# A graph network on one core: eight unit transposes and four sums per turn in another order on TensorE, GpSimd's bias behind the seams, one wait moved, the last norms interleaved

### What is the reference?

```python
def layer_norm(x, g, b): ...
# layer 0: GATv2 attention over 40000 edges (sorted by dst), 1250 nodes, 512 features, 8 heads
h  = layer_norm(x, ln1_g, ln1_b)
xl = h @ Wl; xr = h @ Wr
e  = einsum(leaky_relu(xl[src] + xr[dst], 0.2), att)      # one score per edge and head
ex = exp(e - segment_max(e, dst)[dst])
out = segment_sum(ex / segment_sum(ex, dst)[dst] * xl[src], dst) + gat_bias
x1 = x + out
x1 = x1 + gelu(layer_norm(x1, ln2_g, ln2_b) @ W1 + b1) @ W2 + b2
x  = plain_norm(x + x1)                                   # rows, no scale
# layer 1
msg  = relu(x[src] + edge_attr @ W_e + b_e)
h    = (1 + eps) * x + segment_sum(msg, dst)
h    = silu(batch_norm(h @ V1 + c1)) @ V2 + c2            # 512 -> 1024 -> 512
out  = plain_norm(x + silu(batch_norm(h)))
```

### What was edited?

In the attention loop PE does units 5, 6 and 7 and then the sums of all four lanes in a row; ACT takes unit 7 directly after 5 and 6, ahead of `keep_window` and the `stage_rows` of lanes 1 to 3. POOL waits for `seam_ready` before it adds the first bias, adds four, waits for `den_ready`, and then does bias and `nrm` of tiles 4 to 9 in turns. DVE's wait for `acc2_in` goes from the first `project_rows` to the first `add_window`. In the last norms the `shift` of group k follows the statistics of group k + 1.

```diff
@@ gpsimd
-            for t in range(NT):
+            pool.wait_ge(S["seam_ready"], 1)
+
+            def add_bias(t):
                 g.tensor_tensor(x_sb[:, t, :], x_sb[:, t, :], gb_bc[:], ALU.add).then_inc(S["xg_ready"], 1)
+
+            for t in range(EARLY):
+                add_bias(t)
             pool.wait_ge(S["den_ready"], 1)
             for t in range(EARLY, NT):
+                add_bias(t)
                 ws = slice(2 * t, 2 * t + 2)
                 g.tensor_tensor(nrm[:, ws, :].rearrange("p w (h c) -> p w h c", c=C),
...
@@ scalar
                 if z:
                     leaky(i, 5)
                     leaky(i, 6)
+                    leaky(i, 7)
                 if i > 1:
                     for j in range(LANES):
                         keep_window(i - 2, j)
                 if more:
                     stage_rows(i + 1, 1)
-                if z:
-                    leaky(i, 7)
-                if more:
                     stage_rows(i + 1, 2)
                     stage_rows(i + 1, 3)
@@ vector
                 if G:
                     dve.wait_ge(S["acc2_done"], G)
+                else:
+                    dve.wait_ge(S["acc2_in"], 12 * 16)
...
-            dve.wait_ge(S["acc2_in"], 12 * 16)
...
-            for k in range(3):
+            def last_stats(k):
...
-                inverse_roots(rstd[:, at], mv[:, at, 1], LN_EPS)
+                v.tensor_scalar(rstd[:, at], mv[:, at, 1], LN_EPS, None, ALU.add).then_inc(S["var_ready"], 1)
+
+            def last_shift(k):
+                roots[0] += 1
+                dve.wait_ge(S["root_ready"], roots[0])
+                at = slice(4 * k, min(NT, 4 * k + 4))
                 v.scalar_tensor_tensor(shift[:, at], mv[:, at, 0], -1.0, rstd[:, at], ALU.mult, ALU.mult).then_inc(S["norm_ready"], 1)
+            last_stats(0)
+            last_stats(1)
+            last_shift(0)
+            last_stats(2)
+            last_shift(1)
+            last_shift(2)
+            dve.wait_ge(S["norm_ready"], 3)
@@ tensor
                 if z:
                     sums_of_rows(i, 5)
                     sums_of_rows(i, 6)
-                if i:
-                    sum_by_dst(i - 1, 0)
-                    sum_by_dst(i - 1, 1)
-                if z:
                     sums_of_rows(i, 7)
                 if i:
-                    sum_by_dst(i - 1, 2)
-                    sum_by_dst(i - 1, 3)
+                    for j in range(LANES):
+                        sum_by_dst(i - 1, j)
                 if z:
                     scores(i, 1)
```

### Where does the old version spend its time?

The page is one execution under the profiler, slowest core; times in us unless marked ns, Lnnn a source line. Parts: engine busy times, 40 slices in busy tenths (PEclk is TensorE's granted clock), DMA queues, the critical chain, the costliest instruction groups (busy, mean ns, idle before and its releaser), DMA issues.

```text
span 1648.3 us, 31430 instructions
## 1 busy us (share of the span) xinstructions
PE 1515.9 (92%) x9848; PEld 908.8 (55%) x9848; DVE 1033.6 (63%) x2044; ACT 826.9 (50%) x1803; POOL 801.1 (49%) x778
## 2 busy tenths in 40 slices
PE   4986999999999999969999999799999999999995
PEld 2444776677767767634444465455555555555553
DVE  4433888888888878883100033678888888883215
ACT  1314777667767767623201001566767767763312
POOL 3106777777777767450000000677777777760000
PEclk9987999999999999979999999899999999999997
DMA  9637777777777767451000004788888888870001
GB/s 312 203 92 224 218 215 214 203 224 219 205 221 228 216 199 211 140 202 64 0 1 0 0 0 121 231 245 260 249 249 248 238 236 238 236 221 1 0 0 62
DMA packets 153011, 273.86 MB, mean 166 GB/s; under 512 B 66106, under 2 KB 93138, under 8 KB 152144
## 3 DMA queue, kind: packets, MB, share of 16 engines
q0 software_dynamic: 56864, 188.89, 38.7%
q1 hardware_dynamic: 95632, 82.49, 17.2%
q10 hardware_dynamic: 352, 0.48, 0.1%
HBM read 255.55 MB, written 18.92 MB: 167 GB/s over the span
## 4 chain that ended last, share of the span: by engine, by line
PE 67%; DMA 16%; DVE 9%; issue 4%; POOL 2%; ACT 1%; SPq 1%; DVEq 0%; POOLq 0%; ACTq 0%
DMA rows<-x_tab,src_idx 11%; PE ps L1471 10%; PE ps L1569 8%; PE ps L1585 7%; PE ps L1437 5%; PE ps L1418 5%; PE ps L1604 5%; PE ps L1614 5%; PE ps L1426 4%; PE ps L1672 4%; PE ps L1652 4%; DVE gat L1072 3%; PE ps L1405 3%; PE ps L1594 2%; DVE rows L1224 1%
## 5 line engine op out<-in xcount | busy, mean ns | idle before, releaser
L509 POOL DMA_INDIRECT gat<-xl_tab,src_idx x352 | 410.3, 1166 | 221.0 <-issue 84.6
L548 POOL DMA_INDIRECT rows<-x_tab,src_idx x352 | 335.2, 952 | 114.4 <-issue 55.8
L1224 DVE TENSOR_TENSOR rows<-rows,ps 128x512 f32<-128x512 f32 x352 | 241.2, 685 | 83.8 <-DMA rows<-x_tab,src_idx 59.0
L741 ACT ACTIVATE rows<-rows 128x512 f32<-128x512 f32 x352 | 222.4, 632 | 115.3 <-DVE rows L1224 113.5
L627 ACT ACTIVATE zr<-ps 128x512 f32<-128x512 f32 x352 | 204.7, 594 | 101.3 <-PE ps L1426 100.8
L1072 DVE TENSOR_TENSOR gat<-gat 128x1024 f32<-128x1024 f32 x176 | 203.8, 1220 | 43.0 <-ACT gat L637 41.1
L1614 PE MATMUL ps<-rows,onehot 128*64 128x256 f32 x1408 | 197.8, 397 | 14.1 <-ACT rows L741 8.3
L1418 PE MATMUL ps<-ident_r,gat_r 128*128 128x128 f32 x1408 | 173.6, 246 | 22.9 <-DMA gat<-xl_tab,src_idx 22.7
L1471 PE MATMUL ps<-gat,onehot 128*64 128x260 f32 x1408 | 183.0, 395 | 10.8 <-DVE gat L1072 10.8
L1418 PEld LDWEIGHTS ps<-ident_r,gat_r 128*128 128x128 f32 x1408 | 148.7, 144 | 52.5 <-issue 42.4
L1426 PE MATMUL ps<-ot,xr_now 128*128 128x256 f32 x704 | 167.8, 320 | 0.0
(11 more groups left out here) (282 smaller groups left out, 2081.4 us busy)
## 6 DMA issues: line engine op xcount, KB each, us to landing
rel_all<-rel_tab SPq DMA_DIRECT2D x176, 128.0 KB
ea_g<-ea_pad SPq DMA_DIRECT2D x176, 64.0 KB
ea_pad<-in_edge_attr_dram SPq DMA_DIRECT2D x1, 10000.0 KB, 34.2
gat<-xl_tab,src_idx POOLq DMA_INDIRECT x352, 4.1
rows<-x_tab,src_idx POOLq DMA_INDIRECT x352, 3.9
W_sb<-in_L_gnn_W_dram SPq DMA_DIRECT2D x4, 1024.0 KB, 13.4
W_sb<-in_L_gnn_W_dram SPq DMA_DIRECT2D x16, 256.0 KB, 4.9
pen<-pen_tab SPq DMA_DIRECT2D x176, 8.0 KB
```

What stands on the lines that cost most here:

```text
L509: g.indirect_dma_start(out=gat[:, ring_of(i, u), :], out_offset=None, in_=xl_tab[:, :], in_offset=bass.IndirectOffsetOnAxis(ap=src_idx[:, ...
L548: g.indirect_dma_start(out=rows2[:, t % RING, :], out_offset=None, in_=x2_tab[:, :], in_offset=bass.IndirectOffsetOnAxis(ap=src_idx[:, t:t ...
L741: a.activation(rows2[:, t % RING, :], rows2[:, t % RING, :], ACT.Relu).then_inc(S["m2_ready"], 1)
L1224: v.tensor_tensor(rows2[:, t % RING, :], rows2[:, t % RING, :], ps[:, pr_bank[t % 4], :], ALU.add).then_inc(S["t_ready"], 1)
```

### How fast was the old version?

| Stretch (us) | What | Length | PE busy | DVE busy | POOL busy | PE clock granted |
|---|---|---|---|---|---|---|
| 0 to 148 | tables, first projections | 148.0 | 104.50 | 61.57 | 37.33 | 0.88 |
| 148 to 699 | attention loop | 551.0 | 534.49 | 468.27 | 393.37 | 0.99 |
| 699 to 744 | seams, norms | 45.0 | 28.73 | 38.22 | 21.86 | 0.73 |
| 744 to 1027 | feed-forward | 283.0 | 282.37 | 45.89 | 3.56 | 1.00 |
| 1027 to 1041 | turn to layer 1 | 14.0 | 4.34 | 4.41 | 5.83 | 0.71 |
| 1041 to 1485 | layer 1's edges | 444.0 | 416.56 | 362.46 | 329.90 | 0.99 |
| 1485 to 1632 | layer 1's matmuls | 147.0 | 142.99 | 44.51 | 6.51 | 0.99 |
| 1632 to 1648.3 | last norms and stores | 16.3 | 1.92 | 8.28 | 2.72 | 0.50 |

### What did the forecast say?

The attention loop was taken as bound by a loop of dependences, no engine always busy. Terms -16.8, +4, -4.3, -0.3, -0.3 sum to -17.7 us from 1650.2: 1632.5, forecast as median 1634, range 1626 to 1647.

### What happened to the run time?

Change in run time: -1.3%.

The changed kernel takes 1634.06 us (median of 4 runs, 1626.01 to 1637.01) against 1653.63 of the kernel before (1650.7 to 1660.62): a ratio of 0.9868, 95% interval 0.982 to 0.9916. The forecast was 1634. The profiled execution has a span of 1630.4 us against 1648.3, 17.9 us less, where the sum of the terms said 17.7.

| Stretch | before | after | difference | forecast |
|---|---|---|---|---|
| start to the first scores(1) | 144.35 | 143.26 | -1.1 | 0 |
| 43 turns, as if all were undisturbed | 540.94 (12.58) | 527.61 (12.27) | -13.3 | -16.8 |
| the rest of the 43 turns (long turns) | 12.31 | 6.30 | -6.0 | +4 |
| last scores(1) to the first feed-forward matmul | 46.28 | 44.03 | -2.3 | -4.3 |
| feed-forward | 283.6 | 285.6 | +2.0 | 0 |

The account below looks back on a forecast made before the run.

Parts of the forecast that it names:

- The loop as a chain of dependences: Attention loop: `scores(i, 1)` starts 0.39 us earlier a turn, over 43 turns -16.8 us.
- The price in the transfers: Attention loop: earlier `rel_all` loads delay the last gather; one more stall and short ones, +4 us (0 to 17).
- rival (a): Attention loop: the gather becomes the brake, 12 of the 16.8 us gone; 1642 us, 1647 if all is; chance 0.18.
- The seams: Behind the attention loop: chain -7.1, rescale +1.0, norms +1.8, sum -4.3 us (-7.1 to -2.6).
- The chain: Seams: seven `seam_t` instructions no longer slowed by POOL's additions, 1.02 us each, -7.1 us.
- The first rescale: Seams: DVE's first rescale meets the fourth bias and waits at most one addition's worth, +1.0 us.
- The twelve instructions: Seams: POOL's twelve instructions behind `den_ready` slow DVE's root and norms, 0 to +3.5 us, middle +1.8.
- The two-port case of the prediction: Seams: if norms are slowed, as in the two-port mode only, the seams give 2.6 us, otherwise 6.1.
- The moved wait: Layer 1's first gathers: the seventh no longer waits 0.57 us for a `project_rows`, -0.3 us (0 to -0.6).
- The last norms: End of kernel: waits for POOL's root go under other groups' statistics, ACT's first rows start later; -0.3 us (+0.5 to -1.1).
- the loop followed: Opposite of the rival that DVE or POOL holds the turn at 12.5 us, only the seams left: 1647 us, chance 0.13.
- no clock fell inside it: Opposite of the rival that gather waits drop PE's clock, 3 us a turn: 1660 to 1672 us, chance 0.07.

Follow-up runs that it names:

- late_fourth: Changed kernel with one more small DVE copy between the third and the fourth multiplication of each turn: 1641.64 us (ratio 0.9923).
- seam_bias: Kernel before with only GpSimd's new order behind the attention loop: 1648.86 us (ratio 0.9972).
- ends: Kernel before with only the moved wait for `acc2_in` and the new order of the last norms: 1653.99 us (ratio 0.9996).
- loop_order: Kernel before with only the new orders of TensorE and ScalarE in the attention loop: 1638.36 us (ratio 0.9899).
- pe_only: Kernel before with only TensorE's new order in the attention loop, ScalarE's left as it was: 1637.2 us (ratio 0.9898).
- bias_held: Changed kernel, but GpSimd adds the biases of tiles 6 to 9 only after DVE has normed tiles 0 to 3: 1624.18 us (ratio 0.9817).
- bias_held6: As `bias_held`, but GpSimd adds six biases instead of four ahead of `den_ready` and does only the six `nrm` behind it: 1631.24 us (ratio 0.9851).
- no_bias: Changed kernel without GpSimd's ten additions of the attention's bias, only the semaphore counted up: 1627.13 us (ratio 0.983).
- rel_late: Changed kernel, but SP's `rel_all` loads also wait for the sums of lanes 0 to 2, so go out behind the last gather: 1638.81 us (ratio 0.9921).
- weights_first: Changed kernel with `weights_T` ahead of `scores(0)` on TensorE and the exponential ahead of lane 3's unit on ScalarE: 1645.11 us (ratio 0.9944).
- weights_gates: `bias_held` with each gather going as soon as its buffer is free, plus the order of `weights_first`: 1635.99 us (ratio 0.9894).

### Why was the prediction right?

**The loop as a chain of dependences: right, by 0.08 us a turn too much.** The turn is 12.27 us and not 12.18. The terms of the prediction were 0.07 from the fourth product to lane 3's loads and 1.03 from there to `scores(1)`; they measured 0.11 and 1.06. `late_fourth` shows that the turn hangs on the fourth multiplication and these two behind it. 13.3 us of the forecast 16.8 came. DVE's rescale slipped by 0.2 us in the median turn (forecast 0.1 to 0.2) and was covered, as foreseen.

**The price in the transfers: the wrong sign.** "I count one such stall more, and 1 us of short ones: +4 us" is the step that failed: the long turns cost 6.0 us less in this pair. That is mostly the lot of the kernel before, which had two turns of 15.2 and 16.2 us in the profile that I read; in them PE waited 1.6 and 1.8 us for a gather, where its longest such wait after the change is 0.7. What the long turns cost beyond 43 undisturbed ones is 12.3, 9.4 and 6.3 us in three kernels with the old order (before, `seam_bias`, `ends`), and 6.3, 5.0, 6.3, 8.1, 8.1 and 9.4 in six with the new one (after, `loop_order`, `pe_only`, `bias_held`, `bias_held6`, `no_bias`): no sign of 4 us more. The margin of the last gather held in nearly all turns: PE waited for gathers in five places of 160 to 670 us, 2.5 us in all. What the prediction left out is that the earlier place takes away DVE's own waits for `rel_all`, 4.8 us in 10 places between 200 and 660 us of the profile before and none after. Each of them is at most 0.9 us, less than the 0.99 us that DVE stands idle ahead of the multiplications anyway, so that they were worth any time is not shown. The rule of the Trainium skill that transfers of SP and GpSimd interleave ("DMA: Bandwidth & Descriptors", section "Issuing engines are not separate DMA queues") did not make the time come out as rival (a). The trace agrees with it as far as it goes: the gather of u = 0 lands about 1 us sooner now that it no longer goes out just behind `rel_all`. What the last gather paid in its place isn't recorded.

**The seams: the chain exact, what follows at the upper bound.** The chain is 7.12 us shorter, for a forecast of 7.1. The first rescale cost 0.7, for 1.0. The twelve instructions cost 4.0 us between `den` and the first feed-forward matmul, above the bound of 3.5 and not the middle of 1.8; `bias_held`, with its norms fast again, gets 3.5 of them back, and `nrm`, which was in no term, was slowed too (5.49 for 5.04). In `late_fourth`, which has the same seams, they cost 2.3, and in `rel_late`, `weights_first` and `seam_bias` 3.7 to 4.0. The sign that the prediction named for this, a first feed-forward matmul only 2 us closer to the loop's end, is there (2.3 us, or 2.4 from the chain's start, just outside the term's own bound of 2.6). The feed-forward at the lower clock behind it, 2 us, was in no term; since fast norms are followed by it too (`no_bias`), it isn't shown to be the change's. The middle between two far bounds was the wrong choice, and the nearest row spoke against it: a copy with one input was slowed like the rest. That the forecast of -4.3 still lies near the median of `seam_bias` (-4.5) is due to the kernel before, whose profile was at the lucky end of its own seams.

The two-port case of the prediction, 2.6 us, agrees with the 2.4 measured against the same profile. The Trainium skill has the rule in a sharper form on another page ("SBUF — State Buffer", section "Who interferes with whom"): of a GpSimd and such a VectorE instruction the second to start is held until the first has ended, and `copy` and `tensor_scalar` can be such instructions. The trace agrees: norms start 1.19 us apart (4.78 / 4), about the 1.04 to 1.45 us of a GpSimd instruction there, and `bn_stats` beside the same work keeps its 0.69.

**The moved wait: right, and too small to see in the time.** The seventh gather of layer 1 no longer waits 0.57 us:

```profile
1021.12 0.96 POOL L554 DMA_INDIRECT rows<-x_tab,src_idx  x1 [0.30 <-DVE rows L1229]
```

The 2.0 us that layer 1's edges took longer, and the 2.5 after them, can't be put down to the change: kernels that have the old order there show 457.0 to 459.7 and 147.0 to 148.5 us in the same stretches, and others with the new one 457.2 to 458.4 and 147.0 to 149.4. In this profile PE ran at the lower clock as the matmuls of layer 1 began, which before it did not:

```profile
1465.80:1469.80 4.00, 3.12 (x15) 3.12 (x16) 1.11 (x2) 0.85 (x2) 0.00 (x0) 0.51 0.01 2
```

**The last norms: a gain, and larger than its bound.** The end got 1.6 us shorter (1.3 to 1.6 in the kernels with the new order), where the range ended at 1.1. Group 0's `shift` came only 0.6 us later relative to the transposes (5.08 against 4.51), as groups 0 and 1 no longer had gaps; before, SP's last stores waited for DVE's last tiles, which now are done 2.7 us sooner, so that the ten stores take 6.02 us in the place of 7.35.

**The whole.** The errors (+3.5 in the turn, -10 in the long turns, +2 in the seams, +2 and +4.8 behind them, -1.3 at the end, -1.1 at the start) cancelled to 0.2 us. The forecast's case was the right one of the four: the loop followed, no gather braked it, and no clock fell inside it; the exactness of the number was luck.

### What carries over to other kernels?

An order of work is worth what it takes off the chain that closes the loop, and that chain can be read from four rows of one turn and tested with one inserted instruction: 0.25 us late, 0.25 us longer. Work that is moved off one slow stretch of VectorE must be put where VectorE does no instruction that GpSimd can hold, or it is paid a second time; here the last four additions belonged behind the norms, which gave the lowest median of the study (1624.18 us; 3.5 us of that over the changed kernel are shown in the traces, while the two ratios, 0.9789 to 0.9846 and 0.982 to 0.9916, still overlap). A profile is one draw: the seams of the kernel before differed by 3.5 us and its long turns by 6 us between kernels that share them, and the same feed-forward took 283.6 to 286.7 us, so bounds of a term should take in a second profile where there is one.

### What was not expected of the hardware?

GpSimd's time for writing out a gather goes with what VectorE does meanwhile. One turn after (POOL, then DVE):

```profile
398.64 0.95 POOL L509 DMA_INDIRECT gat<-xl_tab,src_idx  x1 [0.30 <-issue]
399.89 1.30 POOL L509 DMA_INDIRECT gat<-xl_tab,src_idx  x1 [0.30 <-issue]
401.50 1.97 POOL L509 DMA_INDIRECT gat<-xl_tab,src_idx  x1 [0.31 <-issue]
403.77 0.95 POOL L509 DMA_INDIRECT gat<-xl_tab,src_idx  x1 [0.30 <-issue]
```

```profile
399.14 4.63 DVE L1076 TENSOR_TENSOR gat<-gat 128x1024 f32<-128x1024 f32 x4 [0.97 <-ACT gat L643]
```

The two gathers under the multiplications took 1.30 and 1.97 us, those at their edges 0.95. It is so through the loop (160 to 670 us): after the change 81 gathers that lie under a multiplication for over 95% of their time took 1.65 us in the mean, and 167 that meet none 1.11; before, 78 took 1.63 and 166 took 1.06. The mean of all rose from 1.18 (376.44 us for 320 gathers, before) to 1.21 (394.97 / 326, after) and 1.27 (`weights_gates`). The share of gathers under the multiplications hardly grew with the shorter turns; some two thirds of the rise after the change are of gathers that meet no multiplication.

With 0.30 us between two, GpSimd's eight gathers so take 12.1 us of the changed kernel's 12.27, not the 11.8 that the prediction worked out from the old turn. That leaves a shorter chain little to gain: single turns of 11.62 us occur in `weights_first` and `weights_gates`, but no kernel tried here has a median turn below 12.26. That the multiplications are the cause of the long gathers was read from where the gathers lie, and not tested by itself.
